# Reordering the preparation stage of a fused AdaLN attention and expert kernel: row fetches, low-rank products, squares, low parts, output rows and two seeds

**Profile.** One profiled execution on the slowest core, in us unless ns is written; L12 is line 12 of the kernel. 1 busy time (PEld: TensorE's weight loads), 2 busy tenths in 40 slices (PEclk: granted clock), 3 DMA queues, 4 the chain that ended last, 5 costly groups with the idle time before them and its releaser, 6 DMA issues. The chain is left out here.

```text
span 1172.0 us, 27735 instructions
## 1 busy us (share of the span) xinstructions
PE 1114.5 (95%) x11356; PEld 930.6 (79%) x11356; DVE 819.3 (70%) x1827; ACT 791.6 (68%) x1106; POOL 699.4 (60%) x579
## 2 busy tenths in 40 slices
PE   6779999999999999999999999999999887999998
PEld 5647788888888888888888888888887677989887
DVE  3778767676767777676767777676766466676776
ACT  4737777877778787878777877877877643243332
POOL 2436776877777677878686876877776762020000
PEclk8989999999999999999999999999999988999999
DMA  9430100010002000100100020010000060000000
GB/s 242 111 117 17 32 20 6 15 48 20 20 2 65 2 20 18 50 20 2 47 20 20 1 66 1 20 48 20 20 2 1 2 181 1 1 19 1 19 19 18
DMA packets 58141, 39.60 MB, mean 34 GB/s; under 512 B 8128, under 2 KB 57344, under 8 KB 57856
## 3 DMA queue, kind: packets, MB, share of 16 engines
q1 hardware_dynamic: 56624, 33.81, 10.4%
q10 hardware_dynamic: 1392, 4.03, 1.3%
HBM read 33.37 MB, written 4.46 MB: 32 GB/s over the span
## 5 line engine op out<-in xcount | busy, mean ns | idle before, releaser
L912 POOL TENSOR_TENSOR pt_lo<-pt 128x1024 f16<-128x1024 f32 x192 | 370.4, 1940 | 180.8 <-ACT pt L969 180.5
L1031 DVE TENSOR_REDUCE gates<-bank 128x1 f32<-128x512 f32 x384 | 261.6, 689 | 147.7 <-PE bank L1113 144.8
L960 ACT ACTIVATE pair<-shift 128x1024 f32<-128x1024 f32 x256 | 263.5, 1029 | 12.4 <-ACT pt L973 0.7
L969 ACT ACTIVATE pt<-pair 128x1024 f32<-128x1024 f32 x192 | 196.0, 1021 | 108.8 <-PE pair L1141 108.1
L1156 PEld LDWEIGHTS bank<-values,pt 128*128 128x128 bf16 x2176 | 196.7, 98 | 80.2 <-issue 52.3
L1156 PE MATMUL bank<-values,pt 128*128 128x65 f16 x2176 | 235.2, 195 | 6.2 <-DVE lat L1057 5.5
L1158 PE MATMUL bank<-values,pt 128*128 128x64 f16 x2176 | 231.8, 192 | 0.0
L1160 PE MATMUL bank<-values,pt_lo 128*128 128x65 f16 x2176 | 230.8, 194 | 0.0
L918 POOL TENSOR_TENSOR pt_lo<-pt 128x512 f16<-128x512 f32 (+3 forms) x256 | 178.5, 723 | 46.3 <-ACT pt L973 46.3
L1158 PEld LDWEIGHTS bank<-values,pt 128*128 128x128 bf16 x2176 | 202.0, 98 | 0.0
L1160 PEld LDWEIGHTS bank<-values,pt_lo 128*128 128x128 f16 x2176 | 201.3, 97 | 0.0
(11 more groups left out here) (226 smaller groups left out, 2292.2 us busy)
## 6 DMA issues: line engine op xcount, KB each, us to landing
turn_by<-rope_cos_by_feature SPq DMA_DIRECT2D x64, 128.0 KB, 3.0
turn_by<-rope_sin_by_feature SPq DMA_DIRECT2D x64, 128.0 KB, 3.0
xs<-in_L_attn_x SPq DMA_DIRECT2D x4, 512.0 KB, 12.0
lat<-in_L_attn_w_o SPq DMA_DIRECT2D x1, 2048.0 KB, 11.2
xs_again<-in_L_attn_x SPq DMA_DIRECT2D x1, 2048.0 KB, 7.9
out<-xs_again SPq DMA_DIRECT2D x3, 512.0 KB, 2.8
lat<-in_L_attn_w_qb ACTq DMA_DIRECT2D x1, 1152.0 KB, 11.9
wq_parts<-wq_hi SPq DMA_DIRECT2D x1, 1152.0 KB, 7.2
```

What stands on the lines that cost most here:

```text
L912: pool.tensor_tensor(out=pt_lo[at][:, :, :].rearrange("p a n -> p (a n)"), in0=full, in1=cut(full), op=ALU.subtract).then_inc(low_ok, 1)
L960: act.activation(s_pair[u % 2][:, :, :], shift_of(item, 1).to_broadcast([P, 2, BW]), ACT.Copy).then_inc(seeded["a"], 1)
L969: act.activation(pt[at][:, :, :], s_pair[u % 2][:, :, :], ACT.Exp).then_inc(exp_done, 1)
L1031: dve.tensor_reduce(out=to, in_=of, axis=AXX, op=ALU.max).then_inc(work_seen["v"], 1)
```

**Timings so far.**

| | before |
|---|---|
| median of 3 runs | 1173.54 us (1173.36 to 1178.49) |
| the profiled execution's own time | 1173.95 us |
| span in the profile | 1172.0 us |
| mean granted TensorE clock | 0.984 |
| PE busy | 1114.5 us, 95% |
| DVE busy | 819.3 us, 70% |
| ACT busy | 791.6 us, 68% |
| GpSimd busy | 699.4 us, 60% |

**Reference program.**

```python
mod = (_silu(L0_c) @ L0_wmod).reshape(1, 6, 1, -1)      # L0_c 1x256, six rows of 256
sa, ca, ga, sb, cb, gb = (mod[:, n] for n in range(6))
ga = (2 * (ga >= 0) - 1) * jnp.maximum(jnp.abs(ga), 0.25)   # gb likewise
h = _layernorm(x, axis=-1) * (1 + ca) + sa              # x 1x2048x256
x = x + ga * attention(h)
h = _layernorm(x, axis=-1) * (1 + cb) + sb
x = x + gb * experts(h)                                 # 8 experts, top 2, 256 -> 128 -> 256

def attention(x):                                       # 16 heads
    q = _rms_norm(x @ w_qa, q_a_norm_w) @ w_qb          # 256 -> 96 -> 16 * (128 + 64)
    kv = x @ w_kva                                      # 256 -> 64 + 64
    c_kv, k_rope = kv[..., :64], kv[..., 64:]
    kv_up = _rms_norm(c_kv, kv_a_norm_w) @ w_kvb        # 64 -> 16 * (128 + 128)
    # 64 rotated features of q per head, and the shared k_rope, get the rotary turn
    scores = q_full @ k_full.T / sqrt(192), causal mask
    return softmax(scores) @ v, heads joined, @ w_o     # 2048 -> 256
```

**Patch.**

- SyncE fetches the third block's rows (block 2) right behind the second's, ahead of the first rotary tables and the four small loads of the norm weights.
- ACT issues the load of `w_qb` behind `modulate(0)`, and normalises block 2 ahead of `turned("q", 0)`.
- PE runs `low_rank(1)` and `flip(2)` ahead of the first two query turns, `low_rank(3)` ahead of both `absorbed` products, and `flip_queries(1)` between these.
- On ACT `squares(2)` and `squares(3)` stand ahead of the rotary weights and `absorbed_high`, which follow in another order.
- On DVE the low parts of blocks 0 to 3 and of the weights stand in another order.
- Output weights and rows 2 and 3 move from the round of the first chunk (-6) to that of query preparation 1 (-9), on PE and DVE.
- The seeds of the first two items (units 1 and 3), which DVE copied, are ACT's. The wait in `shift_rows` follows DVE's count of seeds.

```diff
 def seed_on_vector(u):
-    return UNITS[u][2] == 2
+    return UNITS[u][2] == 2 and u >= FIRST_UNIT[2]
...
             tokens(1)
+            tokens(2)
             rotary(0)
...
-            tokens(2)
             rotary(1)
...
             normalise(0)
+            modulate(0)
             act.dma_start(wqb, k["w_qb"].rearrange("p (h n) -> p h n", h=H)).then_inc(ld_qb, 16)
             act.dma_start(qnw[:, :], k["q_norm"].rearrange("(p a) -> p a", a=1)).then_inc(ld_qn, 16)
-            modulate(0)
...
             squares(0)
             modulate(1)
+            normalise(2)
             turned("q", 0)
             turned("q", 1)
             twins(0)
-            normalise(2)
...
             normalise(3)
-            rotary_weights(moves[0:4])
 
             squares(2)
             high(0, 2)
             modulate(3)
             high(1, 0)
             high(1, 1)
+            rotary_weights(moves[0:4])
+            twins(2)
+
+            squares(3)
             absorbed_high(0)
+            high(1, 2)
             absorbed_high(1)
-            twins(2)
-            rotary_weights(moves[4:8])
-
-            squares(3)
-            high(1, 2)
             high(2, 0)
             high(2, 1)
+            rotary_weights(moves[4:8])
...
+            low(0, 2)
             mean_squares(2)
-            low(0, 2)
             rotated(2)
             scaled(2)
             low(1, 0)
             low(1, 1)
+            rotary_low(0, 4)
+
+            mean_squares(3)
             absorbed_low(0)
+            rotated(3)
+            low(1, 2)
             absorbed_low(1)
-            rotary_low(0, 4)
-
-            mean_squares(3)
-            low(1, 2)
-            rotated(3)
             low(2, 0)
             low(2, 1)
             scaled(3)
...
             flip(1)
+            wait_side_seen(pe, SIDE_AT["v", 1])
+            low_rank(1)
+
+            flip(2)
             pe.wait_ge(ld_qb, 16)
             wait_side_seen(pe, SIDE_AT["k", 0])
             turned("q", 0)
             wait_side_seen(pe, SIDE_AT["k", 1])
             turned("q", 1)
-            wait_side_seen(pe, SIDE_AT["v", 1])
-            low_rank(1)
-
-            flip(2)
...
             pe.wait_ge(ht_ok, 3 * KD + KD)
+            low_rank(3)
+
             absorbed(0)
+            flip_queries(1)
             absorbed(1)
-            low_rank(3)
-
-            flip_queries(1)
             flip_keys(2)
...
-                    if item >= SHIFTS:
-                        act.wait_ge(seeded["v"], item - SHIFTS + 1)
+                    if item >= SHIFTS and SEEDS["v"][FIRST_UNIT[item - SHIFTS + 1]] > 0:
+                        act.wait_ge(seeded["v"], SEEDS["v"][FIRST_UNIT[item - SHIFTS + 1]])
...
-                    if r == CHUNK_ROUND[0]:
+                    if r == PREP_ROUND[1]:
                         for n in (2, 3):
                             before["output_rows"](dve, n)
...
-                    if r == CHUNK_ROUND[0]:
+                    if r == PREP_ROUND[1]:
                         for n in (2, 3):
                             before["output_weights"](pe, n)
```

More of the change, by code:

```diff
@@ L638, in vector @@
             low(1, 1)
-            absorbed_low(0)
-            absorbed_low(1)
             rotary_low(0, 4)
             mean_squares(3)
+            absorbed_low(0)
+            rotated(3)
             low(1, 2)
-            rotated(3)
+            absorbed_low(1)
             low(2, 0)
```

**Forecast.** The start of the score rounds was taken as the bound, set in preparation by instruction order across PE, ACT, DVE and GpSimd. Gains of 1.4 + 1.4 + 1.0 = 3.8 us took 1173.5 to 1169.7 us, range 1166.3 to 1172.8.

**Outcome.** The kernel needs nearly the same time, 0.24% less.

| | before | changed |
|---|---|---|
| median of 22 runs each | 1175.25 us (1172.05 to 1178.49) | 1172.09 us (1169.06 to 1175.07) |
| ratio, 95% interval | | 0.9976, 0.9968 to 0.9985 |
| the profiled execution: own time, span | 1173.95 us, 1172.0 us | 1172.82 us, 1170.9 us |
| PE busy, DVE busy, ACT busy | 1114.5, 819.3, 791.6 us | 1118.5, 818.0, 793.3 us |

The changed kernel is 3.2 us faster by the medians. The two profiled executions differ by only 1.1 us, and PE is busy 4 us longer in the changed one though it has the same number of instructions. Another 2.3 us of PE's longer busy time lies in the first 64 us.

What follows compares the result with a forecast made beforehand.

Steps and rivals of the forecast that it cites:

- the term of 1.0 us for the seeds: Score rounds: two seeds (0.69 us, one after 0.67 us of waiting) leave nearly full DVE; about 1 us kept.
- the preparation's 1.4 us: Preparation: low(1, 2) at 50.7 instead of 52.07, modulation at 51.8 instead of 53.19; gate rows and query products follow, 1.4 us.
- Only the start counts, and a lead there is carried to the end.: Whole kernel: nothing after the first 100 us is touched, so what counts is how much sooner score rounds start.
- The way to the other side that the prediction named: Preparation: ACT, behind later query turns and w_qb load, with wider seeds, delays block 1 some 3 us; 1175 us; slower 0.03.
- The earlier fetch frees the ring by 1.5 us.: Preparation's cycle of PE, ACT, DVE, GpSimd: block 2's rows keep DVE waiting 4.79 us; fetching them sooner gives 1.5 us.
- Block 2's squares move up about 3 us and block 3's about 5, since they no longer stand behind weights.: Preparation: squares at 41.70 move up about 3 us, at 50.48 about 5 us, no longer behind absorbed weights.
- The output rows go into DVE's wait, 1.4 us.: Before the first maximum: output rows 2 and 3, 1.39 us, go into DVE's 2.58 us wait for GpSimd; 1.4 us gained.

**Why the prediction was right, and where a step was wrong.**

**Main cause.** The change makes the kernel 3 us faster (1175.25 to 1172.09 us; 3.0 us between the means at the same mean clock) because the score rounds start 3.3 us sooner, and from there the attention runs at a fixed pace. In the profiles the first seed, the copy that opens the first unit of scores, comes at 80.93 instead of 84.25 us. About 2 us of it is the preparation (first query turned at 63.93 instead of 66.02 us), and 1.35 us is the output rows, which DVE now scales while it waits for GpSimd.

**How near the forecast came.** A gain of 3.8 us was forecast, from 1173.5 to 1169.7 us, and 3.2 us was measured, from 1175.25 to 1172.09 us. Of the 2.4 us between the two end points, 1.7 us is the starting point, which was the median of three runs and came out higher with 22; the gain makes up the other 0.6 us. In the gain two misses partly cancel, which is luck: the term of 1.0 us for the seeds was nothing, and the preparation's 1.4 us was 2.1 us in the changed kernel's trace.

**"Only the start counts, and a lead there is carried to the end."** Right. In the changed kernel with its two moved seeds back on DVE, whose granted clock in the first rounds was that of before (0.86 from 70 to 94 us), the lead is 3.34 us at the first seed and still 3.35 us at 889 us, near the end of the attention (885.88 against 889.23 us). In the changed kernel's own trace, at 0.57 in the same stretch, the lead fell to 0.15 us by 100 us; it is 0.4 us at 113 us and stays there up to 870 us.

**"The preparation keeps 1.4 us of some 5 us, as the low parts stay on DVE."** The size can't be told from 2 us by the times, and the way to it was another. The low part that releases the modulation of the gate rows came at 48.93 us, not at 50.7, so 3.14 us of the lead reached the modulation instead of 1.4 us. Then TensorE, at a granted clock of about 0.8 instead of 1.00, took 1.7 us of it (weight loads 5.01 us instead of 3.32 us). That the gate rows came 1.44 us sooner (61.90 against 63.34 us), as forecast, is two misses that cancel. The first query products then came 3.4 us sooner (60.97 against 64.4 us), because the output products, 3.27 us before, took 1.95 us at the higher clock; DVE, busy with the last low part up to 63.9 us, let 2.09 us through. With only the preparation changed the kernel took 1173.6 us, 1.3 us below before, with an interval that just reaches no gain (0.9981 to 1.0001). The way to the other side that the prediction named, ACT holding block 1 back by some 3 us, didn't come: block 1's squares were 0.75 us sooner (31.86 against 32.61 us).

**"The earlier fetch frees the ring by 1.5 us."** Wrong. With the fetch put back the kernel took 1171.23 us, no more than the changed one, and block 2's rows had landed at 18.52 us all the same. The difference to 23.68 us before comes without the fetch; what is left in the diff that bears on it is the load of w_qb, issued 4.6 us later in the changed kernel and 5.4 us later in this run, and that alone wasn't tried. The later load put a new wait in: in the changed kernel DVE stood 1.99 us for the query norm behind w_qb.

**"Block 2's squares move up about 3 us and block 3's about 5, since they no longer stand behind weights."** Right: 3.65 and 6.49 us. And these orders matter more than the prediction gave them: with the orders of blocks 2 and 3 as before, and all else changed, the kernel took 1175.27 us, the whole gain gone. In that trace block 2's squares are 1.71 us later than in the changed kernel and block 3's 7.8 us, of which the clock had a part.

**"The output rows go into DVE's wait, 1.4 us."** Right: 9.69 us instead of 11.04 us from the first turned query to the first maximum, in every kernel that had the rows there (9.68 to 9.71), and 11.03 to 11.08 us in every kernel that had not.

**"Two seeds less on DVE keep 1 us."** Wrong, and this is the term that was too much in the sum of 3.8 us. With the seeds back on DVE the time was the same (1171.95 against 1172.09 us; 0.0 us apart, with a standard error near 0.5, once a line through all runs corrects both to the same mean clock). The moved seed is 1.04 us wide on ACT and stands ahead of an exponential; in two kernels in which extra products held the clock, the lead fell from 4.71 to 3.76 us there. At the second full exponential, 7 us on, it is back at 4.71 us, as ACT waits about 1 us for PE ahead of each of them. Rows that show DVE busy don't show that DVE is what the next exponential waits for.

**What the prediction didn't speak of: the clock.** In the changed kernel's own trace TensorE stood at 1.2 GHz from about 70 to 90 us, and the 3.3 us at the first seed were 0.15 us at the first full exponential. With 24 extra products, whose results nothing uses, it stayed at 2.4 GHz; the first exponential came at 86.66 instead of 90.15 us (1.07 us of this was there at the first turned query), and the median was 1170.14 instead of 1172.09 us. The long stretch at the lower clock isn't in every run of this code: the kernel with the seeds back, the same up to the first seed, was at 1.00 again from 82 us on. Whether the change makes such a stretch likelier isn't settled. Over all runs both kernels have the same mean granted clock (0.9848 and 0.9849), but a mean over 1172 us doesn't tell where the clock was low: both profiled executions have 0.984, and before's stood lower from 32 to 36 and from 60 to 64 us (0.60 and 0.57), where the changed one's was at 1.00.

**What stays open.** How large the preparation's part is, and how it divides between the early orders (low_rank(1) and the normalisation of block 2 ahead of the query turns) and the late ones. Its lead was 2.1 us in two traces and 0.55 us in the kernel with only the preparation changed, and part of the 2.1 us may be before's lower clock at 32 and 60 us. The late orders are worth 1.1 us by the trace less the clock. By the times, corrected to equal clock in the same way, they are worth 2.4 us and the two changes to the rounds 2.0 us, with standard errors near 0.5. That is 4.4 us for a gain of 3.0 us, so either the parts don't add up, or the early orders and the two moved loads cost something; these weren't undone alone, but for the fetch.

**What to carry to other kernels.**

A wait of one engine for another, in front of the first link of a fixed chain, is the place for work that must be done anyway: 1.39 us of work put into 2.58 us of waiting gave 1.35 us, in every kernel that had it. Where several engines take turns in a ring, try to put what the next block needs ahead of what only the end needs; here that was done on three engines together, and no run shows one of them alone. And when a gain of a few microseconds is looked for in one pair of traces, first lay the granted clock of both beside it, stretch by stretch: here it hid 3 us of a lead of 3.3 us.

**What the runs showed of the hardware that was not expected.**

TensorE's clock, once down, came back at quite different times in nearly the same code: it stood at 0.50 for about 7 us in the trace of the kernel with its seeds back and for about 20 us in that of the changed kernel (70 to 90 us), with PE busy 3.8 to 4.0 of each 4 us from 74 us on in the long one. What it costs differs from place to place. In the rounds of the kernel before up to the first seed, 7 us at the lower clock cost 1.1 us (18.23 us from the first turned query to the first seed, 17.12 us with the clock held). Behind the first seed, where ACT's exponentials wait for the score products of PE, the changed kernel took 19.39 us to the first full exponential at the lower clock and 16.26 us with its seeds back and the clock at 1.00 from 82 us on. The landing of a load moved with a load that another engine issued: block 2's rows took 11.8 us to land where ACT had issued the 1152 KB of w_qb 1.6 us ahead of them, and 4.4 us where it issued w_qb 1.6 us behind them.
